# First attention: k projected without padding, q in four masked layouts, weighted sum through four column tiles

## The diff under test

The q weights are laid out four times, each with three of every four heads set to zero, with the heads in their natural order of 8 rows; the k weights are kept as they are. k is then projected once per batch (one matmul) and serves both units; q takes two masked projections per unit, and a score is again a product over 32 rows, in which only one head's 8 rows of q are not zero. A unit now holds other heads (2u and 2u+1 of every four), so the transposes and the normalisation index them otherwise. The weighted sum writes the four column blocks of 32 in turn for each half, where it wrote two blocks alternately. VectorE's bias addition becomes one of 128 elements for k (in even units) and one of 256 for q.

```diff
         X = c.X
 
         w_raw = sb("w_raw", [P, 2, D])
-        w_pad = sb("w_pad", [P, 2, 4, P])
-        b_pad = sb("b_pad", [P, 2, 2, 2])
+        w_pad = sb("w_pad", [P, 5, P])
+        b_pad = sb("b_pad", [P, 2, 3])
         bv_all = sb("bv_all", [P, D])
         bo_all = sb("bo_all", [P, D])
         ctx_in = sb("ctx_in", [P, 2, D])
         xn_in = sb("xn_in", [P, 2, D])
         xcT = sb("xcT", [P, 2, 2, P])
-        qkT = sb("qkT", [P, 2, 4, P])
+        qT = sb("qT", [P, 2, 2, P])
+        kT = sb("kT", [P, 2, P])
         v1 = sb("v1", [P, 2, HEADS, 32])
         mx = sb("mx", [P, 2, UH])
         sd = sb("sd", [P, 2, UH, P])
...
                 u, pb = s % 2, s // 2
                 if live(0):
                     dve.wait_ge(qk_proj, i + 1)
-                    dve.tensor_tensor(qkT[:, u, :, :], psP[:, :, :],
-                                      b_pad[:, u, :, :].rearrange("p a g -> p (a g)").unsqueeze(2)
-                                      .to_broadcast([P, 4, P]), ALU.add).then_inc(qk_ready, 1)
+                    if u == 0:
+                        dve.tensor_scalar(kT[:, pb, :], psP[:, 2, :], b_pad[:, 0, 2:3], None, ALU.add)\
+                           .then_inc(k_ready, 1)
+                    dve.tensor_tensor(qT[:, u, :, :], psP[:, 0:2, :],
+                                      b_pad[:, u, 0:2].unsqueeze(2).to_broadcast([P, 2, P]),
+                                      ALU.add).then_inc(qk_ready, 1)
                     if u == 0:
                         dve.wait_ge(v_proj, b + 1)
                         if live(3):
...
                     dve.wait_ge(op_done, i - 2)
                     dve.reciprocal(rden[:, :], o[:, :, DEPTH0]).then_inc(rden_done, 1)
                     dve.wait_ge(rden_done, i - 2)
-                    dve.tensor_tensor(on[:, q, 64 * (1 - u):64 * (1 - u) + 64]
-                                      .rearrange("p (n d) -> p n d", d=DEPTH0),
-                                      o[:, :, 0:DEPTH0],
-                                      rden[:, :].unsqueeze(2).to_broadcast([P, UH, DEPTH0]),
+                    dve.tensor_tensor(on[:, q, :].rearrange("p (n j d) -> p j n d", j=4, d=DEPTH0)
+                                      [:, 2 * (1 - u):2 * (1 - u) + 2, :, :],
+                                      o[:, :, 0:DEPTH0].rearrange("p (g n) d -> p g n d", g=2),
+                                      rden[:, :].rearrange("p (g n) -> p g n", g=2).unsqueeze(3)
+                                      .to_broadcast([P, 2, 4, DEPTH0]),
                                       ALU.mult).then_inc(on_done, 1)
                 if live(1):
                     v = 1 - u
...
                         pe.wait_ge(qk_ready, i)
                     if live(3):
                         pe.wait_ge(pt_ready, i * 2 - 4)
-                    for qk in range(2):
-                        for g in range(2):
-                            mm = pe.matmul(psP[:, 2 * qk + g, :], w_pad[:, qk, 2 * u + g, :],
-                                           xcT[:, pb, qk, :], start=True, stop=True)
+                    if u == 0:
+                        pe.matmul(psP[:, 2, :], w_pad[:, 4, :], xcT[:, pb, 1, :], start=True, stop=True)
+                    for g in range(2):
+                        mm = pe.matmul(psP[:, g, :], w_pad[:, 2 * u + g, :], xcT[:, pb, 0, :], start=True, stop=True)
                     mm.then_inc(qk_proj, 1)
                     if u == 0:
                         if live(3):
...
                 if live(1):
                     v = 1 - u
                     pe.wait_ge(qk_ready, i)
+                    pe.wait_ge(k_ready, b + 1 - (1 - u))
                     if live(2):
                         pe.wait_ge(sd_done, i - 1)
                     for g in range(2):
                         for blk in range(4):
                             r = slice(32 * blk, 32 * blk + 32)
-                            mm = pe.matmul(psS[:, blk, g, :], qkT[r, v, g, :], qkT[r, v, 2 + g, :],
+                            mm = pe.matmul(psS[:, blk, g, :], qT[r, v, g, :], kT[r, ((s - 1) % 4) // 2, :],
                                            start=True, stop=True)
                     mm.then_inc(s_done, 1)
                 if live(4) and u == 0:
...
                         if part == 1 and live(0):
                             pe.wait_ge(qk_ready, i + 1)
                         for n in range(4):
-                            mm = pe.transpose(bank[:, n, :], pr[:, u, 4 * part + n, :], c.ident[:, :])
+                            mm = pe.transpose(bank[:, n, :], pr[:, u, 2 * n + part, :], c.ident[:, :])
                         mm.then_inc(pt_done, 1)
                 if live(4) and u == 0:
                     pe.wait_ge(onT_ready, b - 1)
...
                         pe.wait_ge(on_done, i - 2)
                     for part in range(2):
                         pe.wait_ge(pt_ready, i * 2 - 3 + part)
-                        for g in range(2):
-                            for blk in (2 * part, 2 * part + 1):
-                                mm = pe.matmul(psO[32 * blk:32 * blk + 32, g, :], v1[:, q, UH * u + 4 * g + blk, :],
-                                               prT[:, 2 * blk + g, :], start=True, stop=True)
+                        for blk in range(4):
+                            mm = pe.matmul(psO[32 * blk:32 * blk + 32, part, :], v1[:, q, 4 * blk + 2 * u + part, :],
+                                           prT[:, 4 * part + blk, :], start=True, stop=True)
                     mm.then_inc(pv_done, 1)
 
             units(pe, body, 3)
...
 
 def laid_out(inputs):
 
-    w0 = np.zeros((P, 2, 4, 4, 32), np.float32)
-    b0 = np.zeros((4, 32, 2, 2, 2), np.float32)
-    for qk, name in enumerate("qk"):
-        w0[:, qk, :, :, :DEPTH0] = np.asarray(inputs["L0_xattn_W" + name]).reshape(D, 4, 4, DEPTH0)
-        b0[:, :DEPTH0, :, qk, :] = np.asarray(inputs["L0_xattn_b" + name]).reshape(2, 2, 4, DEPTH0).transpose(2, 3, 0, 1)
+    w0 = np.zeros((P, 5, 4, 4, DEPTH0), np.float32)
+    b0 = np.zeros((4, 4, DEPTH0, 2, 3), np.float32)
+    w_q = np.asarray(inputs["L0_xattn_Wq"]).reshape(D, 4, 4, DEPTH0)
+    b_q = np.asarray(inputs["L0_xattn_bq"]).reshape(4, 4, DEPTH0)
+    for j in range(4):
+        w0[:, j, :, j, :] = w_q[:, :, j, :]
+        b0[:, j, :, j // 2, j % 2] = b_q[:, j, :]
+    w0[:, 4] = np.asarray(inputs["L0_xattn_Wk"]).reshape(D, 4, 4, DEPTH0)
+    b0[:, :, :, :, 2] = np.asarray(inputs["L0_xattn_bk"]).reshape(4, 4, DEPTH0, 1)
     def padded(a, axis):
 
         a = np.asarray(a)
```

More of the change, by code:

```diff
@@ L166, in first_attention @@
         qk_proj, qk_ready, v_proj, v_ready = sem("qk_proj"), sem("qk_ready"), sem("v_proj"), sem("v_ready")
+        k_ready = sem("k_ready")
         s_done, mx_done, sd_done, exp_done = sem("s_done"), sem("mx_done"), sem("sd_done"), sem("exp_done")
@@ L178, in _ @@
             sp.dma_start(c.ident[:, :], io["c_ident"]).then_inc(ld_w, 16)
-            sp.dma_start(w_pad[:, :, :, :], io["l_w0_pad"]).then_inc(ld_w, 16)
-            sp.dma_start(b_pad[:, :, :, :], io["l_b0_pad"]).then_inc(ld_w, 16)
+            sp.dma_start(w_pad[:, :, :], io["l_w0_pad"]).then_inc(ld_w, 16)
+            sp.dma_start(b_pad[:, :, :], io["l_b0_pad"]).then_inc(ld_w, 16)
             for n, w in enumerate(("Wv", "Wo")):
@@ L1730, in laid_out @@
     local["l_b1x"] = np.stack([inputs["L1_xattn_bq"], inputs["L1_xattn_bk"]], 1)
-    return {**local, "l_w0_pad": w0.reshape(P, 2, 4, P), "l_b0_pad": b0.reshape(P, 2, 2, 2)}
+    return {**local, "l_w0_pad": w0.reshape(P, 5, P), "l_b0_pad": b0.reshape(P, 2, 3)}
 def kernel(**inputs):
```

## What the kernel has to compute

```python
def _L0_xattn_ref(query, key, value, Wq, bq, Wk, bk, Wv, bv, Wo, bo):
    D_MODEL, NUM_HEADS, DEPTH = 128, 16, 8
    q = _split_heads(query @ Wq + bq)          # [B, 16 heads, 128, 8]
    k = _split_heads(key @ Wk + bk)
    v = _split_heads(value @ Wv + bv)
    logits = jnp.einsum('bhqd,bhkd->bhqk', q, k) / jnp.sqrt(jnp.float32(DEPTH))
    attn = jax.nn.softmax(logits, axis=-1)
    out = jnp.einsum('bhqk,bhkd->bhqd', attn, v)
    out = out.transpose(0, 2, 1, 3).reshape(B, S, D_MODEL)
    return out @ Wo + bo

x = x + _L0_xattn_ref(_layernorm(x, axis=-1), ctx_1024, ctx_1024, ...)
```

## The kernel as it stood

| | |
|---|---|
| median of three runs | 2148.55 us (2146.58 to 2152.33) |
| profiled execution, its own time | 2148.91 us |
| its span in the trace | 2147.1 us |
| PE busy over the span | 1878.2 us (87%) |
| DVE busy | 1654.6 us (77%) |
| ACT busy | 1381.1 us (64%) |
| POOL busy | 1494.0 us (70%) |

### One profiled run, no edit

One profiled execution on the slowest core, in us unless ns is written; L12 is line 12 of the kernel. 1 busy time (PEld: TensorE's weight loads), 2 busy tenths in 40 slices (PEclk: granted clock), 3 DMA queues, 4 the chain that ended last, 5 costly groups with the idle time before them and its releaser, 6 DMA issues.

```text
span 2147.1 us, 72127 instructions
## 1 busy us (share of the span) xinstructions
PE 1878.2 (87%) x30548; PEld 1343.6 (63%) x30548; DVE 1654.6 (77%) x2683; ACT 1381.1 (64%) x2428; POOL 1494.0 (70%) x715
## 2 busy tenths in 40 slices
PE   6994190648999999999999999999999999999996
PEld 5773160425666676676666667666667666666765
DVE  5885012558889898888988888888888888898884
ACT  3552030116777777777787877777777777777773
POOL 0000505028888888888888888888888888888883
PEclk9996595769999999999999999999999999999999
DMA  1000141111221112111121111211112211111111
GB/s 45 6 5 22 54 118 44 27 56 45 72 54 38 36 34 75 49 40 37 38 73 50 39 36 37 73 50 40 34 37 55 71 40 36 37 34 42 41 39 26
DMA packets 122702, 95.90 MB, mean 45 GB/s; under 512 B 43809, under 2 KB 112802, under 8 KB 122402
## 3 DMA queue, kind: packets, MB, share of 16 engines
q1 hardware_dynamic: 120354, 87.31, 16.0%
q0 software_dynamic: 2048, 4.20, 0.7%
HBM read 29.59 MB, written 5.24 MB: 16 GB/s over the span
## 4 chain that ended last, share of the span: by engine, by line
PE 59%; ACT 12%; DVE 3%; issue 3%; POOL 2%; DMA 0%; SPq 0%; DVEq 0%; POOLq 0%; ACTq 0%
PE d_psQK L1478 16%; PE d_psM L1575 8%; PE d_psV L1541 6%; PE d_psV L1490 6%; PE d_psS L1561 4%; PE d_psT L1520 4%; PE d_psT L1499 3%; PE d_psT L1510 3%; PE d_psM L1613 3%; ACT L1380 3%; ACT d_gate L1380 2%; ACT d_qT L1359 2%; ACT d_sq L1349 2%; PE d_psM L1600 2%; PE d_psT L1541 2%
## 5 line engine op out<-in xcount | busy, mean ns | idle before, releaser
L1087 POOL TENSOR_TENSOR d_rn<-d_ss,d_mhalf 128x16 f32<-128x16 f32 x192 | 558.5, 2909 | 59.2 <-DVE d_ss L1196 57.8
L1079 POOL TENSOR_TENSOR d_ts<-d_raw,d_tab 128x1024 f32<-128x1024 f32 x192 | 503.8, 2624 | 71.0 <-ACT d_raw L1329 71.0
L1107 POOL TENSOR_TENSOR d_sd<-d_sd,d_rden 128x512 f32<-128x512 f32 x192 | 322.5, 1680 | 105.2 <-DVE d_rden L1173 105.1
L1478 PE MATMUL d_psQK<-d_w_qkv,d_xsT 128*128 128x512 f32 x768 | 383.9, 624 | 3.3 <-ACT d_xsT L1316 2.4
L1188 DVE TENSOR_TENSOR d_tc<-d_psQK,d_tab 128x1024 f32<-128x1024 f32 x192 | 234.8, 1223 | 113.6 <-ACT d_raw L1329 113.4
L1329 ACT ACTIVATE d_raw<-d_psQK 128x1024 f32<-128x1024 f32 x192 | 196.6, 1024 | 110.8 <-PE d_psQK L1478 109.6
L1196 DVE TENSOR_REDUCE d_ss<-d_sq 128x16 f32<-128x1024 f32 x192 | 233.1, 1214 | 13.8 <-ACT d_sq L1349 13.7
L1180 DVE SCALAR_TENSOR_TENSOR d_qr<-d_rn,d_rs 128x1024 f32<-128x1024 f32 x192 | 234.7, 1222 | 5.5 <-POOL d_rn L1087 5.3
L1203 DVE TENSOR_TENSOR d_rs<-d_tc,d_ts 128x1024 f32<-128x1024 f32 x192 | 233.6, 1217 | 0.9 <-POOL d_ts L1079 0.5
L1349 ACT ACTIVATE d_sq<-d_raw 128x1024 f32<-128x1024 f32 x192 | 202.8, 1056 | 4.7 <-ACT d_raw L1329 0.4
L1490 PE MATMUL d_psV<-d_w_qkv,d_xsT 128*128 128x512 f32 x384 | 202.7, 610 | 0.0
(11 more groups left out here) (190 smaller groups left out, 4393.0 us busy)
## 6 DMA issues: line engine op xcount, KB each, us to landing
d_vm<-d_v SPq DMA_DIRECT2D x384, 64.0 KB, 2.1
d_vs<-d_v SPq DMA_DIRECT2D x384, 64.0 KB, 2.1
d_w_qkv<-in_L_ffn_Wqkv SPq DMA_DIRECT2D x36, 256.0 KB, 3.5
b_w<-in_L_ffn_W SPq DMA_DIRECT2D x16, 256.0 KB, 3.1
d_w<-in_l_w SPq DMA_DIRECT2D x18, 192.0 KB, 2.9
d_w_o<-in_l_wo SPq DMA_DIRECT2D x12, 256.0 KB, 5.1
d_xs<-d_Y SPq DMA_DIRECT2D x48, 64.0 KB, 2.0
d_xs<-d_Y SPq DMA_DIRECT2D x48, 56.0 KB, 2.1
```

Source lines behind the costliest of these rows:

```text
L1079: pool.tensor_tensor(ts[:, i % 2, :, :].rearrange("p (a h) d -> p a h d", a=2), raw[:, i % 2, :, :].rearrange("p (a h) d -> p a h d", a=2) ...
L1087: pool.tensor_tensor(rn[:, i % 2, :], ss[:, i % 2, :], mhalf[:, :], ALU.pow).then_inc(rn_done, 1)
L1107: pool.tensor_tensor(e, e, rden[:, i % 2, :].unsqueeze(2).to_broadcast([P, UH, KEYS]), ALU.mult)\
L1478: mm = pe.matmul(psQK[:, qk, :], xsT[:, n % 2, :], w_qkv[:, l % 2, at:at + UH * DH], start=True, stop=True)
```

## Expected

TensorE's issue order was taken to bound the first attention: 0.73 (projections) plus 0.30 (weighted sum) gives at most 1.03 us per batch, taken as 0.75, times 16 batches 12 us; 2148.55 - 12 = 2136.5 us, range 2129 to 2144.

## On the chip

Faster: a run takes 0.75% less time than it did.

The changed kernel takes 2132.29 us (median, 2123.32 to 2135.9) against 2148.55 us before; the ratio is 0.9925, 95% interval [0.9907, 0.9943], so it is faster by 12 to 20 us. The profiled execution took 2132.29 us itself, its span in the trace is 2130.5 us.

A forecast was written before the change was run, and what follows sets the result against it.

The forecast's parts named there:

- TensorE's own order of issue: First attention: TensorE, busy 28.96 of 30 us, sets the end by its issue order, with short waits in between.
- VectorE's smaller work: First attention: VectorE's work shrinks a little, 512 elements becoming 128 once and 256 twice; its waits for projections shorten.
- Projections: First attention, per batch: eight matmuls of about 0.24 us become five, taking 0.73 us off TensorE.
- Weighted sum: First attention: with four column tiles only the half after ScalarE's second copy gains, about 0.15 us per unit, 0.30 per batch.
- the discount: First attention, per batch: at most 1.03 us saved, taken as 0.75 for waits that reappear and the new semaphore.
- The wait that was looked for: Odd unit: transposes reading ScalarE's exponential have 0.51 us slack, about covering the 0.48 us of projections taken out.
- The other side: Weighted sum: four column tiles hinder each other, doubling it, 27 us added against 12 saved, some 2164 us; slower: chance 0.06.
- later stages stay as they are: Stages after the first attention: claimed unchanged, so only the 12 us saved comes off 2148.55 us.

## Looking back

### Why the prediction was right, and where it was off

The kernel went from 2148.55 to 2132.29 us; the forecast was 2136.5 us, in a range of 2129 to 2144 us. The main cause is TensorE's issue time in the first attention: 0.90 us less per batch (17.05 against 18.85 us for two), with the stage's last write 14.6 us earlier. About two thirds of it come from the projections that fell away and a third from the weighted sum, as the runs with one part alone show: they shorten the stage by 10.1 us and 5.2 us, both together by 15.0 us.

- That TensorE's own order of issue bounds the stage was right, and VectorE's smaller work (per batch, two bias additions of 512 elements became one of 128 and two of 256) does not matter in its steady part. With VectorE's addition made as long as before (128x512, 0.69 us) two batches took 17.07 us instead of 17.05; with TensorE's four projections put back and VectorE's short additions kept they took 18.22 us, the same as with the weighted sum changed and the old projections (18.24 us).
- Projections: eight matmuls become five, forecast at 0.73 us a batch. With these alone two batches went from 18.85 to 17.61 us, 0.62 us a batch. The term was 0.11 us too large: the even unit (the first of a batch's two) got 0.24 us shorter, as counted, but the odd one 0.38 us (4.35 to 3.97) instead of 0.48. In that run the odd unit's projection loads end at 109.01 us, just as ScalarE's copy of the earlier weighted sum does (108.99 us), and TensorE's transposes that read the copy start at 109.05 us; before the change the copy was done 0.38 us ahead of them (105.89 and 106.27 us).
- Weighted sum: forecast was that only the half behind ScalarE's second copy of the transposed probabilities can gain, 0.15 us per unit, 0.30 per batch. The place was right: TensorE stands until that copy ends, 0.33 us now and 0.13 us before. The size was 0.20 us per unit: the eight loads behind the copy took 0.36 us and now take 0.16. The estimate had halved the difference between the sum's 0.85 us and the 0.54 us that 16 loads of the scores take in four row tiles; but that rate is 0.27 us for eight, slower than the 0.16 us of four column tiles, and the 0.85 us held the wait of 0.13 us. At the turn of TensorE's loop, once in two batches, the 0.20 us is lost again (idle before the projections 0.52 us instead of 0.31 us). With this part alone two batches took 18.24 us, 0.61 us less, so the net of 0.30 us per batch came out as forecast by luck, two misses that cancel: 0.40 us gained instead of 0.30, and 0.10 us lost at the turn. The Trainium skill says on the page "TensorEngine Tiling (Array Packing)", Key Properties, that different tiles can load weights and multiply in parallel; this trace agrees, as eight loads of 0.11 us each lie within 0.16 us. The Trainium skill warns on the same page, PSUM Bottleneck, that after a fourfold speedup of TensorE the copy out of PSUM may become the limit; the trace agrees in part, as TensorE waits 0.33 us for ScalarE's copy out of PSUM, but this copy feeds the sum, and it was waited for before the change too.
- The step that was mis-sized is the discount: from 1.03 us per batch at most (0.73 for the projections and 0.30 for the sum), 0.28 us was taken off for waits that reappear and the new semaphore, which left 0.75. Measured are 0.90 us, a loss of 0.13 us. The wait that was looked for, on ScalarE's exponential in the odd unit, did not appear: the exponential ends at 98.77 us and its reader starts at 98.90 us, 0.13 us later, where the slack was 0.51 us before the change. The time forecast is 4 us too high; 16 batches times 0.15 us make 2.4 us of it, and most of the rest lies in later stages.
- The other side, four column tiles that hinder each other (2164 us), did not come: with the tiles changed alone the kernel took 2142.97 us against 2150.08 us before on the same chip, a ratio of 0.9971 [0.9953, 0.9988].
- That later stages stay as they are holds for their code, not to the microsecond: of the 16.6 us between the two profiled executions 2 us lie there. The run with VectorE's long addition suggests that such differences come by themselves: it ended this stage within 0.2 us of the changed kernel and yet came to the first shifted copy inside the local transformer 5 us sooner, through stages of the same code. One execution of each was profiled, and the cause was not sought.

### What to carry to other kernels

Where one in-order engine is busy nearly all of a steady loop, count what its instruction stream loses or gains per turn, then check for each removed piece which other engine's result it would have to wait for; here the piece behind ScalarE's second copy gained and the piece before it could not. Look at the loop's turn apart from its middle: here the same saving was worth 0.20 us in the middle and nothing at the turn. Small products that each use a quarter of the array's columns were quicker here through the four column blocks in turn than through two alternately, but the gain ended at the copies that feed them. Work saved on an engine that had slack (VectorE here) was worth nothing in the loop; a run that puts that work back alone shows it.

### What the runs showed of the hardware

Eight weight loads of 128x32 went through four column tiles in turn in 0.16 us and through two alternating tiles in 0.36 us, 0.02 against 0.045 us a load. So by the rows of the loads going from two tiles to four gave a little more than a factor of two.

At the turn of TensorE's loop, once in two batches, the idle time ahead of the projections was 0.31 us before (0.30 us with the lean projections alone) and 0.51 to 0.52 us in the four kernels with four column tiles in turn, in the stretches shown; some other turns took longer, 0.48 us once before and up to 0.68 us in the changed kernel. In the middle of the loop, in the same stretches, it is 0.20 us in every kernel. Measured from the end of ScalarE's second copy, the first projection load of a turn comes after 0.72 us before (109.13 to 109.85) and 0.73 us in the changed kernel (100.68 to 101.41); in the middle of the loop it comes after 0.62 us before (104.77 to 105.39) and 0.40 us after (96.90 to 97.30). So at the turn the shorter second half of the sum brings nothing, and about 0.2 us of the gain is missing there. What fills the 0.72 us, no run shows.
